# Per-domain attention over 16,384 samples: input loads in three batches, values in T's banks, input transposed in two lumps, its permutation on GpSimd

**Trace summary.** One profiled execution on the slowest core, in us unless ns is written; L12 is line 12 of the kernel. 1 busy time (PEld: TensorE's weight loads), 2 busy tenths in 40 slices (PEclk: granted clock), 3 DMA queues, 4 the chain that ended last, 5 costly groups with the idle time before them and its releaser, 6 DMA issues.

```text
span 8811.4 us, 330146 instructions
## 1 busy us (share of the span) xinstructions
PE 7720.8 (88%) x114183; PEld 6534.0 (74%) x114183; DVE 6290.0 (71%) x10883; ACT 6266.3 (71%) x12559; POOL 5757.1 (65%) x6421
## 2 busy tenths in 40 slices
PE   5888888889888889888988888988898888898886
PEld 4777777777777777777777777777777777777775
DVE  5577777777777777777777777777777777777776
ACT  2677777777777777777777777777777777777774
POOL 1466666666666666666666666666666666666666
PEclk8999999999999999999999999999999999999997
DMA  2455555555555555555555555555555555555553
GB/s 47 107 141 134 138 135 138 133 139 137 136 135 140 136 137 135 138 134 137 137 138 134 141 134 138 136 138 134 139 137 136 134 142 132 136 137 137 133 127 100
DMA packets 1965495, 1166.69 MB, mean 132 GB/s; under 512 B 1585936, under 2 KB 1839512, under 8 KB 1965459
## 3 DMA queue, kind: packets, MB, share of 16 engines
q1 hardware_dynamic: 1857747, 742.36, 37.4%
q0 software_dynamic: 107712, 423.86, 15.6%
HBM read 220.91 MB, written 216.28 MB: 50 GB/s over the span
## 4 chain that ended last, share of the span: by engine, by line
PE 54%; DMA 19%; SPq 9%; issue 7%; ACT 4%; POOL 4%; ACTq 2%; DVE 1%; POOLq 0%; DVEq 0%
DMA xsw<-xt 19%; PE ps_s L816 12%; PE ps_t L828 9%; PE ps_v L837 8%; PE ps_y L797 8%; SPq L288 7%; PE ps_y L854 7%; PE ps_pt L787 5%; PE ps_xt L773 3%; ACT xt L652 3%; SPq L290 2%; PE ps_bk L846 2%; POOL o_sb L381 1%; POOL n_sb L377 1%; ACTq L652 1%
## 5 line engine op out<-in xcount | busy, mean ns | idle before, releaser
L394 POOL TENSOR_TENSOR e_sb<-e_sb,sm 100x500 f32<-100x500 f32 x1650 | 1899.9, 1151 | 2155.6 <-DVE sm L590 2155.5
L816 PE MATMUL ps_s<-xbd,t_sb 128*100 128x100 f32 x16500 | 1902.9, 264 | 798.3 <-DMA xsw<-xt 786.3
L816 PEld LDWEIGHTS ps_s<-xbd,t_sb 128*100 128x100 f32 x16500 | 1627.5, 172 | 905.5 <-issue 831.5
L709 ACT ACTIVATE t_sb<-ps_t 128x500 f32<-128x500 f32 x1650 | 969.4, 587 | 1694.5 <-PE ps_t L828 1694.4
L602 DVE TENSOR_REDUCE mx<-ps_s 100x10 f32<-100x500 f32 x1650 | 1115.5, 676 | 921.1 <-PE ps_s L816 919.1
L587 DVE TENSOR_REDUCE sm<-e_sb 100x10 f32<-100x500 f32 x1650 | 1106.7, 671 | 677.6 <-ACT e_sb L725 633.1
L720 ACT ACTIVATE vbd<-ps_v 50x320 f32<-50x320 f32 x3300 | 1419.9, 430 | 92.2 <-PE ps_v L837 72.0
L837 PEld LDWEIGHTS ps_v<-wv,xbd 64*50 64x50 f32 x33000 | 1253.8, 130 | 267.1 <-issue 52.5
L797 PE MATMUL ps_y<-pt_sb,vbd 114*64 114x50 f32 x33000 | 1308.3, 226 | 0.0
L837 PE MATMUL ps_v<-wv,xbd 64*50 64x64 f32 x33000 | 1287.7, 225 | 0.0
L797 PEld LDWEIGHTS ps_y<-pt_sb,vbd 114*64 114x64 f32 x33000 | 1099.5, 138 | 217.2 <-issue 15.2
(11 more groups left out here) (109 smaller groups left out, 10004.3 us busy)
## 6 DMA issues: line engine op xcount, KB each, us to landing
yst<-yt SPq DMA_DIRECT2D x330, 625.0 KB, 4.0
xbd<-xt SPq DMA_DIRECT2D x660, 187.5 KB, 5.4
xsw<-xt SPq DMA_DIRECT2D x660, 187.5 KB, 5.5
a_sb<-a_tab SPq DMA_DIRECT2D x1650, 64.0 KB, 2.8
xbd<-xt SPq DMA_DIRECT2D x660, 125.0 KB
xsw<-xt SPq DMA_DIRECT2D x660, 125.0 KB
xin<-in_x,x_idx POOLq DMA_INDIRECT x660, 3.9
out_y<-o_sb,o_idx POOLq DMA_INDIRECT x660
```

What stands on the lines that cost most here:

```text
L394: nc.gpsimd.tensor_tensor(v, v, r, ALU.mult).then_inc(S["e_norm"], 1)
L816: last = nc.tensor.matmul(ps_s[0:TOK, q * TOK:(q + 1) * TOK], t_sb[:, BUF3[b], q, :, :].rearrange("p r i -> p (r i)"), xbd[:, b, q, :, :]. ...
```

**Starting point.**

| | us |
|---|---|
| median of three timed runs (8794.0 to 8802.44) | 8797.77 |
| the profiled execution | 8813.26 |
| its span, first to last instruction | 8811.4 |

**Computes.**

```python
idx = domain_ids - 1
keys = jnp.einsum('bfe,eo->bfo', inputs, W_key)
values = jnp.einsum('bfe,eo->bfo', inputs, W_Value)
querys = jnp.einsum('bfe,beo->bfo', inputs, W_Query_domains[idx])
...
scores = jnp.einsum('bihd,bjhd->bhij', q, k) / np.sqrt(HD)
attn = jax.nn.softmax(scores, axis=-1)
out = jnp.einsum('bhij,bjhd->bihd', attn, v).reshape(b, f, e)
out = jax.nn.relu(out + jnp.einsum('bfe,eo->bfo', inputs, W_Res))
mean = jnp.mean(out, axis=-1, keepdims=True)
var = jnp.mean(jnp.square(out - mean), axis=-1, keepdims=True)
out = (out - mean) * jax.lax.rsqrt(var + EPS) * gamma + beta
```

**Patch.** Four edits are made together.

- The loads of x go in three batches instead of two: chunks 0 and 1, chunks 2 and 3, and chunk 4. The first waits for V of chunk 1 of the item before instead of chunk 2. At the first item of a block it still waits for the block's last lump.
- V runs on all four quarters of the array. The second copy of x, xsw, has each sample on the other half of the partitions, so that V of pairs 0 to 2 is computed on the upper rows and V of pairs 3 and 4 on the lower. Its output lies behind T in T's two banks (ps_t2), the bank ps_v is gone, and wv holds the weights four times. ACT therefore waits for V before it copies T (a new wait on v_mm ahead of L709), and its copies of V read 50x384 instead of 50x320.
- The freed bank goes to ps_xt, which becomes two banks: the input is transposed in two lumps of five features instead of three of 4, 3 and 3. Each is evicted by one ACT instruction over both banks, both in slot 3.
- The permuting copy of xin to xint goes from ACT (slot 1) to POOL (slot 1, behind the scatter).

```diff
-XT_LUMPS = [(0, 4), (4, 3), (7, 3)]
+XT_LUMPS = [(0, 5), (5, 5)]
+V_PAIRS = [(0, 1, 2), (3, 4)]
-X_LOADS = [(0, 3), (3, 5)]
-X_LOAD_OF = [0, 0, 0, 1, 1]
+X_LOADS = [(0, 2), (2, 4), (4, 5)]
+X_LOAD_OF = [0, 0, 1, 1, 2]
...
+        ps_v = ps_t2[:, :, HW_:HW_ + 3 * E].rearrange("p r (q e) -> p r q e", e=E)
-        wv = sb("wv", [P, E])
+        wv = sb("wv", [P, 2, E])
-        vbd = sb("vbd", [P, U, PC, H, 2, HD])
+        vbd = sb("vbd", [P, U, PC + 1, H, 2, HD])
...
-                        ge(sp, S["v_mm"], (t - 5) * U - 2)
+                        ge(sp, S["v_mm"], (t - 5) * U - 3)
                         load_x(t, 0)
+                    if "front" in on and u == 3:
+                        ge(sp, S["v_mm"], (t - 5) * U - 1)
+                        load_x(t, 1)
...
                         ge(sp, S["v_mm"], (t - 5) * U)
-                        load_x(t, 1)
+                        load_x(t, 2)
...
+                    if u == 1 and "xt" in on:
+                        pool.wait_ge(S["x_in"], (t + 1) * 32)
+                        pool.sem_inc(S["pool_go"], 1)
+                        ge(pool, S["xt_mm"], t * 2)
+                        pool.sem_inc(S["pool_go"], 1)
+                        nc.gpsimd.tensor_copy(xint[0:NP, :, :, :].rearrange("p f s e -> p s f e"), xin[0:NP, :, :, :]
+                                              ).then_inc(S["xc_done"], 1)
...
-                    if "xt" in on and u == 1:
-                        act.wait_ge(S["x_in"], (t + 1) * 32)
-                        ge(act, S["xt_mm"], t * 3)
-                        nc.scalar.activation(
-                            xint[0:NP, :, :, :].rearrange("p f s e -> p s f e"), xin[0:NP, :, :, :], ACT.Copy
-                        ).then_inc(S["xc_done"], 1)
...
                     if "xt" in on and u == 3:
                         x_out(t, 0, on)
-                    if "xt" in on and u == 4:
-                        x_out(t, 2, on)
                     if "front" in on:
                         c, b = chunk(t, u), BUF3[u]
                         act.wait_ge(S["t_mm"], c + 1)
+                        ge(act, S["v_mm"], c)
...
-                        for q in range(PC):
-                            for s in range(2):
-                                k = slice(s * E, (s + 1) * E)
-                                last = nc.tensor.matmul(ps_v[s * E:s * E + F, q * E:(q + 1) * E],
-                                                        xbd[k, b, q, s, :], wv[k, :], start=True, stop=True)
+                        for i in range(3):
+                            for r in range(2):
+                                for e in range(2):
+                                    if i < len(V_PAIRS[r]):
+                                        q, k = V_PAIRS[r][i], slice(r * E, (r + 1) * E)
+                                        xs = xbd[k, b, q, e, :] if r == e else xsw[k, b, q, :]
+                                        last = nc.tensor.matmul(ps_v[e * E:e * E + F, r, i, :], xs, wv[k, e, :],
+                                                                start=True, stop=True)
```

More of the change, by code:

```diff
@@ L124, in sem @@
             return ctx.enter_context(nc.semaphore(name))
-        ps_s, ps_pt, ps_v, ps_y, ps_bk, ps_xt = (
+        ps_s, ps_pt, ps_y, ps_bk = (
             ctx.enter_context(nc.psum_tensor(n, [P, 512], F32))
-            for n in ("ps_s", "ps_pt", "ps_v", "ps_y", "ps_bk", "ps_xt"))
+            for n in ("ps_s", "ps_pt", "ps_y", "ps_bk"))
         ps_t2 = ctx.enter_context(nc.psum_tensor("ps_t2", [P, 2, 512], F32))
+        ps_xt = ctx.enter_context(nc.psum_tensor("ps_xt", [P, 2, 512], F32))
         ps_t = ps_t2[:, 0, :]
-        a_banks = [(ps_t2[:, 1, :], ps_xt), (ps_y, ps_bk)]
+        ps_v = ps_t2[:, :, HW_:HW_ + 3 * E].rearrange("p r (q e) -> p r q e", e=E)
+        a_banks = [(ps_xt[:, 0, :], ps_xt[:, 1, :]), (ps_y, ps_bk)]
         ident = sb("ident", [P, P])
         perm_id = sb("perm_id", [P, P])
-        wv = sb("wv", [P, E])
+        wv = sb("wv", [P, 2, E])
         a_tab = sb("a_tab", [P, D, H, E])
@@ L260, in _ @@
                     c0 = r * E + s * HD
-                    sp.dma_start(wv[s * E:(s + 1) * E, r * HD:(r + 1) * HD],
-                                 w_v[:, h * HD:(h + 1) * HD]).then_inc(S["wvr_in"], 16)
+                    for k in range(2):
+                        sp.dma_start(wv[k * E:(k + 1) * E, s, r * HD:(r + 1) * HD],
+                                     w_v[:, h * HD:(h + 1) * HD]).then_inc(S["wvr_in"], 16)
                     sp.dma_start(wres[s * E:(s + 1) * E, c0:c0 + HD],
@@ L636, in _ @@
             act.wait_ge(S["act_c"], 2 + D)
-            act.wait_ge(S["wvr_in"], 8 * 16)
+            act.wait_ge(S["wvr_in"], 12 * 16)
             act.sem_inc(S["setup_act"], 1)
@@ L644, in x_out @@
                 f0, nf = XT_LUMPS[g]
-                act.wait_ge(S["xt_mm"], t * 3 + g + 1)
+                act.wait_ge(S["xt_mm"], t * 2 + g + 1)
                 if "lag" in on and g == 0:
@@ L651, in x_out @@
                         act.wait_ge(xb_in[b], (t - 5) * 64)
+                xv = ps_xt[:, :, :].rearrange("p a (f q) -> p q (a f)", f=4)
                 nc.scalar.activation(
                     xt[:, bass.ds(t // ITS % 2 * NP, NP), bass.ds(t % ITS * FI + f0, nf)],
-                    ps_xt[:, 0:nf * NP].rearrange("p (f q) -> p q f", f=nf), ACT.Copy).then_inc(S["xt_ev"], 1)
+                    xv[:, 0:NP, 0:nf], ACT.Copy).then_inc(S["xt_ev"], 1)
             def square(k, s):
@@ L720, in body @@
                             last = nc.scalar.activation(
-                                vbd[r, b, :, :, s, :],
-                                ps_v[r, 0:PC * E].rearrange("p (q h d) -> p q h d", q=PC, h=H), ACT.Copy)
+                                vbd[r, b, :, :, s, :].rearrange("p (g q) h d -> p g q h d", g=2),
+                                ps_v[r, :, :, :].rearrange("p g q (h d) -> p g q h d", h=H), ACT.Copy)
                         last.then_inc(S["v_ev"], 1)
@@ L751, in _ @@
             pe.wait_ge(S["wk_in_s"], 16)
+            nc.tensor.matmul(ps_t2[:, 1, HW_ + 2 * E:HW_ + 3 * E], ident[:, :], ident[:, 0:E], start=True, stop=True)
             for d in range(D):
@@ L770, in x_turn @@
                 f0, nf = XT_LUMPS[g]
-                ge(pe, S["xt_ev"], t * 3 + g)
+                ge(pe, S["xt_ev"], t * 2 + g)
                 for f in range(nf):
-                    last = nc.tensor.transpose(ps_xt[:, f * NP:(f + 1) * NP],
+                    last = nc.tensor.transpose(ps_xt[:, f // 4, f % 4 * P:f % 4 * P + NP],
                                                xint[0:NP, f0 + f, :, :].rearrange("p s e -> p (s e)"),
@@ L858, in body @@
                         x_turn(t, 0)
-                    if "xt" in on and u == 3:
-                        x_turn(t, 2)
             over(pe, {"first": (0, 1), "seventh": (6, 7), "xt": XT, "xt_on": (0, NI + 1), "front": FRONT, "lag": LAG,
```

6 lines of the change are left out of this document (3 added, 3 removed).

**Predicted.** POOL's loop, with its new copy, was taken to bound the changed kernel: its five terms sum to 23.4 us per item against 25.88 before, 818 us less over 330 items, so 7980 us. The range was 7570 to 8450 us.

**Effect.** New time over old: 0.9327, so faster.

| | us | ratio to before | 95% interval |
|---|---|---|---|
| before (8794.0 to 8802.44) | 8799.43 | 1 | |
| changed (8200.32 to 8208.82) | **8208.07** | 0.9327 | 0.931 to 0.9343 |

The change gains 591 us; I had forecast 8797.8 - 7980 = 818.

What follows compares the result with a forecast made beforehand.

Steps and rivals of the forecast that it cites:

- half a microsecond too late: At a block's first item the first load batch lands about 10.5 us behind S of slot 3, once in five items.
- The loop's mechanism: POOL's chain from S of slot 3 back to it an item later sets the time: 23.4 us per item; chance 0.5.
- the five terms: S of slot 3 to slot 4's normalisation, then POOL's slots 4, 0, 1, then slot 2's normalisation, handover, PT and AV.
- Slot 0: a normalisation of 1.03 ... 4.3: POOL's slot 0: normalisation 1.03 us, affine pair 3.14, short index copy; 0.76 us wait for DVE's scaling goes: 4.3 us.
- The eviction of 625 columns: ACT's eviction of one transposed input lump, put at 0.67 us.
- its place matters: POOL's copy, 1.35 us, stands between slot 1's scatters and slot 2's normalisation, for which PE's transposes of slot 3 wait.
- PE and ACT bind: Rival: POOL's steps overlap better, PE's 21.4 us and ACT's delays give 22.2 us per item, 7580 us; chance 0.18.
- The copy is slow: Rival: POOL's copy takes 2 to 3.07 us, near the two-input price, 8190 to 8550 us; chance 0.16.
- the clock still falls: Rival: PE's waits for POOL leave it at 1.2 GHz in slot 3, 24.4 us per item, 8310 us; chance 0.08.
- Slower than before: Rival: sharing DVE's way to memory stretches POOL's copy to 5.0 us, the loop to 27.1, 9200 us; chance 0.06.
- POOL's wait for DVE below 700 us: Sign in the profile: POOL's total wait for DVE, 2155 us before the change, falls below 700 us.
- in slot 3 above all: Sign in the profile: PT waits for the normalisation, mostly in slot 3, which hardly happened before the change.

Runs made afterwards that it cites:

- the lump moved: The changed kernel with DVE's first scaling ahead of slot 4's sum, second transpose lump at the end of PE's slot 3, its eviction in slot 4: 8159.73 us.

**Why the prediction was right or wrong.**

- **The loads, right.** S's wait went from 786 to 27 us and the clock from 0.951 to 0.987, and the loads alone gain 738 us. That a block's first item is "half a microsecond too late" fits by luck: these items take 24.46 us in the mean against 24.0 to 24.15 of the others, but their median is 24.00. S waited at the first items of 11 of the 66 blocks, 2.4 us each, nearly always every fifth block, and not at the rest; what singles these out is open.
- **The loop's mechanism, right but for one stretch (the copy, below); its sum 0.6 us short.** From the timelines above, the five terms are, measured and forecast: S of slot 3 to slot 4's normalisation 7.21 and 7.0; slot 4 4.84 and 4.83; slot 0 4.83 and 4.3; slot 1 4.73 and 4.96; slot 2 2.38 and 2.3. Together 23.99 and 23.4. With the blocks' first items the mean is 24.05, so 0.65 x 330 = 215 of the 228 us between 7980 and 8208.
- **The term that was mis-sized: "Slot 0: a normalisation of 1.03 ... 4.3".** I took away the 0.76 us that POOL waited for the scaling and kept the short normalisation. POOL did come later, and the wait went. But then the scaling started first, at 4007.94 against 4008.17, and the normalisation took 1.61 us instead of 1.02, the scaling 0.96; before, the normalisation started first and took 1.03, and the scaling 1.64. In both cases, the one that started first made the other wait. The Trainium skill (SBUF — State Buffer, "SBUF: two separate sides") states it as a rule: VectorE with two inputs and GpSimd take their shared port for the whole instruction, and the later one is blocked. The trace agrees as to who pays; the price, 0.59 us, is less than the 0.73 us that the scaling still ran (4008.17 to 4008.90), and the scaling, at 0.96, took a little longer than its 0.82 us in slot 4.
- **The eviction of 625 columns** took 0.755 us in the mean, not 0.67, twice in the first term: most of its 0.21.
- **The copy, right in size, wrong in weight.** 1.273 us on the mean against 1.35. But "its place matters", and the sum that put it fully on the path, hold only for time beyond PE's own slot 2. I had summed the same loop before the change to 21.1 us; with the loads alone it measured 23.15 in the median item. From slot 1's normalisation to S of slot 3 the way through PE takes 4020.56 - 4013.49 = 7.07 us there (PE's S less POOL's normalisation), 1.26 more than the 3.51 + 2.3 that I had added up on POOL; most of the rest is slot 0, where the wait for the scaling stayed (5.05 against 4.3). I compared the loop with PE's work of a whole item, 21.4 us, and not with PE's work between the loop's own points.
- **V, right in size, not in worth.** From V to the next group 0.66 became 0.44, the 0.22 forecast. V's twenty halves begin within 0.29 us (4016.90 to 4017.19), 15 ns apart in the mean; before, on two quarters, 27 ns. The Trainium skill's floor of 25 ns between starts (TensorE: Matmul & The Clock Gate, "Wait — 56ns, not 53.3ns?") does not hold for halves on different quarters here. What V alone saves was not measured; with the lumps beside it, it saved nothing (the copy back on ACT against the loads alone).
- **The rivals.** "PE and ACT bind" at 22.2 us did not come, even with the copy off POOL: 24.02. "The copy is slow" and "the clock still falls" did not come. "Slower than before" came in one experiment (two batches), and with the copy in slot 3 the time was back at the kernel before; neither through a stretched copy, but through what waits behind it.
- **The signs.** I had wanted POOL's wait for DVE below 700 us; it is 1225. The waits of 1.75 and 1.93 us in slots 3 and 4 lie where my own sum leaves the work to PE, ACT and DVE (its last and first terms), so that figure contradicted the sum. And PT waits "in slot 3 above all" is wrong: in the item above it waits 0.34, 0.74 and 0.29 us in PE's slots 0, 1 and 2 (for the normalisations of slots 4, 0 and 1) and not in slot 3, where PE comes from the first lump just as the normalisation ends.

**What to carry to other kernels.**

When a stall goes, sum every loop that passes through the same two points, by each engine between these points; a loop that is well below the bound as a whole can be level with it in one stretch, and then an edit on either side is worth only the difference. Test the edits of a bundle one by one: here one of four gave more than all of them, and without that one the other three lost 4.6%. Where two engines share a way to memory, ask which of two instructions starts first, as that decides who pays, and move the one with slack.

**What was unexpected.**

POOL's copy seems to hold a small operation of DVE for as long as it runs. In the traces of the seven kernels with the copy on POOL, lhalf took over 0.5 us 335 times (never with the copy in slot 3, and never in the three kernels with the copy on ACT). Each time it began 0.60 to 0.68 us ahead of the copy's recorded start and ended 0.04 us behind its end: 262 of 330 items with two batches, 53 with the lump moved, 8 in the changed kernel. Where it began 0.69 us or more ahead, or behind the start, it took under 0.45 us. Why the window lies ahead of the copy was not settled; POOL's second scatter stands there, and without a copy behind it (the copy in slot 3) lhalf took 0.23 us beside it. The Trainium skill (SBUF — State Buffer, "SBUF: two separate sides") has whichever engine starts first keep the shared port, where DVE's operation has two inputs or runs in a two-port mode. lhalf has one input, and no run here shows in which mode it ran.
